# Second attention of a two-layer block: paired score maxima, alternating row groups, sums into x on GpSimd

## The diff under test

The maxima are taken for two PSUM banks at once (`unit_max`, 64 operations in place of 128). The two kinds of scores are issued alternately, matmul by matmul, in opposite row groups (`scores`). The expert outputs of batch 1 (tiles 2 and 3) are combined on VectorE ahead of the first maxima, those of batches 2 and 3 on GpSimd, tile by tile, as four products and four sums each. The query splits of those batches move to GpSimd as well. The negation of the maxima moves to ScalarE. The attention's output is added into x on GpSimd, with tanh of the gate multiplied into the values once instead. The attention output has one PSUM bank instead of two, and the transposes share bank 7. The diff is cut; the bodies of the functions that it replaces stand in the kernel above.

```diff
...
             o_rec = scope.enter_context(nc.sbuf_tensor("o_rec", [P, 2, QH], F32))
-            o_tok = scope.enter_context(nc.sbuf_tensor("o_tok", [P, 2, QH, HD], F32))
+            o_tok = scope.enter_context(nc.sbuf_tensor("o_tok", [P, 2, 2, QH, HD], F32))
         yb = sb("yb", [P, YRING, D])
...
         NSTEP = NB * STEPS
-        STATS_AT, APPLY_AT = {0: 1}, {1: 1}
-        SPLIT_AT = {1: 2, 3: 3}
-        QFLIP_AT = {2: 4, 3: 5, 5: 6, 7: 7}
+        STATS_AT, APPLY_AT, COMBINE_AT, SPLIT_AT = {}, {}, {7: 5}, {}
+        QFLIP_AT = {4: 4, 6: 5, 9: 6, 12: 7}
         for nb in range(2, NB):
             at = (nb - 2) * STEPS
-            STATS_AT[at + 6], APPLY_AT[at + 8] = nb, nb
-            SPLIT_AT[at + 13], SPLIT_AT[at + 17] = 2 * nb, 2 * nb + 1
+            if nb > 2:
+                COMBINE_AT[at + 3], COMBINE_AT[at + 7] = 2 * nb, 2 * nb + 1
+            STATS_AT[at + 13], APPLY_AT[at + 14] = nb, nb
+            SPLIT_AT[at + 15], SPLIT_AT[at + 16] = 2 * nb, 2 * nb + 1
             for k in range(4):
-                QFLIP_AT[at + (15, 17, 19, 21)[k]] = 4 * nb + k
...
+        QBANK = (4, 5, 6, 4)
         D_STATS, D_APPLY, D_FLIP, D_LOGITS, D_STATS2, D_APPLY2, D_ROUTE = 4, 6, 8, 9, 9, 11, 10
...
                                  neg_mT[G * jj:G * (jj + 1), mq % 2, :].bitcast(F32)).then_inc(mrow_in, 16)
-                if mq in (2, 3):
-                    load_y(2 * mq)
-                    load_y(2 * mq + 1)
+                if mq == 4:
+                    load_y(6)
+                    load_y(7)
             for c in (2, 3):
...
+            adds = [0]
+            def combine(n):
+                pool.wait_ge(yk_in[n % 2], 16 * (n // 2 + 1))
+                pool.wait_ge(x_done[1], n)
+                for k in range(TOP0):
+                    y = yk[:, n % 2, k]
+                    pool.tensor_tensor(y, y, weight_of[:, n, k:k + 1].broadcast_to([P, D]), ALU.mult).then_inc(pool_chain, 1)
+                adds[0] += TOP0
+                for k in range(TOP0):
+                    pool.wait_ge(pool_chain, 1 + adds[0])
+                    ins = pool.tensor_tensor(x[:, n], yk[:, n % 2, k], x[:, n], ALU.add)
+                    if k == TOP0 - 1:
+                        ins.then_inc(x_done[1], 1)
+                    else:
+                        ins.then_inc(pool_chain, 1)
+                        adds[0] += 1
+            def q_split(n):
+                q8 = xn[:, n].rearrange("p (j g d) -> p j g d", g=G, d=HD)
+                buf = q_tok[:, n % 2]
+                pool.wait_ge(xn_ready, NT + n + 1)
+                pool.wait_ge(qT_ready, 4 * (n // 2))
+                pool.tensor_copy(buf[:, :, :, 0:8].bitcast(F32R), q8).then_inc(qtok_ready, 1)
+                pool.wait_ge(qtok_ready, 3 * n + 1)
+                pool.tensor_tensor(buf[:, :, :, 8:16], q8, buf[:, :, :, 0:8], ALU.subtract).then_inc(qtok_ready, 1)
+                pool.tensor_copy(buf[:, :, :, 16:24], buf[:, :, :, 0:8]).then_inc(qtok_ready, 1)
+            def add_o(qi):
+                b, q = qi // 4, qi % 4
+                xs = x[:, 2 * b:2 * b + 2, q * QH * HD:(q + 1) * QH * HD]
+                pool.wait_ge(ot_read, qi + 1)
+                pool.tensor_tensor(xs, o_tok[:, qi % 2].rearrange("p s i d -> p s (i d)"), xs, ALU.add).then_inc(o_added, 1)
+            pool.wait_ge(v_set, 1)
+            pool.wait_ge(tanh_done, 1)
+            pool.tensor_scalar(v1[:, :, :, 0:HD], v1[:, :, :, 0:HD], tanh_g[:, 1:2], None, ALU.mult).then_inc(v_set, 1)
             ln_rstd(6, (0, 1))
             ln_rstd(7, (2, 3))
+            q_split(2)
+            q_split(3)
+            combine(4)
             for step in range(NSTEP):
                 b, k = step // STEPS, step % STEPS
-                if step in STATS_AT and step:
+                if step in COMBINE_AT:
+                    combine(COMBINE_AT[step])
+                if step in STATS_AT:
                     ln_rstd(6 + STATS_AT[step], (2 * STATS_AT[step], 2 * STATS_AT[step] + 1))
+                if step in SPLIT_AT:
+                    q_split(SPLIT_AT[step])
+                if step % 4 == 2 and step > 4:
+                    add_o(step // 4 - 1)
                 if b == NB - 1 and k in (D_STATS, D_STATS + 1):
...
                                    ALU.subtract).then_inc(actlo_done, 1)
+            add_o(4 * NB - 1)
             w_low(0, 0)
...
                     sc.wait_ge(ot_ready, qi - 1)
-                sc.activation(oq[:, qi % 2], bank[6 + qi % 2], ACT.Copy).then_inc(oq_saved, 1)
+                sc.activation(oq[:, qi % 2], bank[6], ACT.Copy).then_inc(oq_saved, 1)
             sc.activation(coef[:, 0:1], half_pow[:, 0:1], ACT.Exp).then_inc(exp_loaded, 1)
...
                 sc.activation(act_hi[:, h], nonlin[:, h], ACT.Copy).then_inc(acthi_done, 1)
+            def save_max(mq):
+                sc.wait_ge(mT_ready, mq + 1)
+                if mq >= 2:
+                    sc.wait_ge(mrow_in, 32 * (mq - 1))
+                sc.activation(neg_mT[:, mq % 2], bank[7][0:QH, 0:S], ACT.Copy, scale=-1.0).then_inc(mT_saved, 1)
             for u in range(4):
                 q_save(u)
+            save_max(0)
             for step in range(NSTEP):
...
                     q_save(QFLIP_AT[step])
-                if step % 4 == 1 and step > 4:
+                if step % 4 == 1 and step // 4 + 1 < 4 * NB:
+                    save_max(step // 4 + 1)
+                if step % 4 == 0 and step:
                     save_oq(step // 4 - 1)
...
+            def s_wait(pr):
+                b, jp, st = pr // 16, pr // 4 % 4, pr // 2 % 2
+                pe.wait_ge(qT_saved, 4 * b + 2 * (jp // 2) + st + 1)
+                if pr >= 2:
+                    pe.wait_ge(max_done, pr - 1)
+            def s_one(pr, m):
+                b, jp, st, gp = pr // 16, pr // 4 % 4, pr // 2 % 2, pr % 2
+                jj, gi = m // 2, m % 2
+                g, j = 2 * gp + gi, 2 * jp + jj
+                last = pe.matmul(bank[2 * (pr % 2) + gi][:, jj * S:(jj + 1) * S],
+                                 qS[32 * g:32 * g + 32, j, (2 * b + st) * P:(2 * b + st + 1) * P],
+                                 kS[32 * g:32 * g + 32, j, b * S:(b + 1) * S], start=True, stop=True)
+                if m == 3:
+                    last.then_inc(s_ready, 1)
+            def s_mm(pr):
+                s_wait(pr)
+                for m in range(4):
+                    s_one(pr, m)
...
+            def st_wait(step):
+                if step == 0:
+                    pe.wait_ge(qT_saved, 4)
                 if step % 4 == 0:
...
                     pe.wait_ge(exp_done, step)
...
+            def st_one(step, m):
+                b, q, gp, tc = step // STEPS, step // 4 % 4, step % 2, step // 2 % 2
+                jj, gi = m // 2, m % 2
+                g, j = 2 * gp + gi, 2 * q + jj
+                last = pe.matmul(bank[4 + gi][:, jj * S:(jj + 1) * S],
+                                 kS[32 * g:32 * g + 32, j, b * S + tc * P:b * S + (tc + 1) * P],
+                                 qS[32 * g:32 * g + 32, j, b * S:(b + 1) * S], start=True, stop=True)
+                if m == 3:
+                    last.then_inc(st_ready, 1)
+            def scores(step, pr):
+                st_wait(step)
+                if pr < NSTEP:
+                    s_wait(pr)
+                for m in range(4):
+                    st_one(step, m)
+                    if pr < NSTEP:
+                        s_one(pr, m)
             def av_mm(step):
-                b, q, gp, tc = step // STEPS, step // 4 % 4, step // 2 % 2, step % 2
+                b, q, gp, tc = step // STEPS, step // 4 % 4, step % 2, step // 2 % 2
                 qi = step // 4
...
                     pe.wait_ge(v_cleared, 2)
-                    pe.wait_ge(v_set, 1)
-                if step % 4 == 0 and qi >= 2:
-                    pe.wait_ge(oq_saved, qi - 1)
+                    pe.wait_ge(v_set, 2)
+                if step % 4 == 0 and qi:
+                    pe.wait_ge(oq_saved, qi)
                 for jj in range(2):
...
                         at = QW * (2 * jj + gi)
-                        last = pe.matmul(bank[6 + qi % 2][at:at + QW, gp * S:(gp + 1) * S],
+                        last = pe.matmul(bank[6][at:at + QW, gp * S:(gp + 1) * S],
                                          v1[:, 2 * b + tc, 2 * q + jj], ex[:, step % 3, 2 * gi + jj, :],
...
                 q_flip(u)
-            for gs in range(8):
-                s_mm(gs)
+            for pr in range(4):
+                s_mm(pr)
             max_flip(0)
-            for gs in range(8, 15):
-                s_mm(gs)
-            st_mm(0)
-            for gs in range(15, 16):
-                s_mm(gs)
+            for pr in range(4, 7):
+                s_mm(pr)
             for step in range(NSTEP):
                 b, k = step // STEPS, step % STEPS
-                if step:
-                    st_mm(step)
-                ahead = 8 * (step // 4 + 2) + 2 * (step % 4)
```

(111 more changed lines are left out.)

## What the kernel has to compute

```python
x = x + tanh(g_xattn[0]) * L0_xattn(layernorm(x), ctx, W_k, b_k, gamma, beta)
x = x + tanh(g_ffn[0])   * L0_ffn(layernorm(x), ...)   # 32 experts, top 4, plus 16 small chunks
x = x + tanh(g_xattn[1]) * L1_xattn(layernorm(x), ctx, ctx)
x = x + tanh(g_ffn[1])   * L1_ffn(layernorm(x), ...)   # 32 experts, top 6, shared expert

def L1_xattn(q, k, v):          # q: 4 x 256 x 256, k = v = ctx: 4 x 256 x 64
    # 32 query heads over 8 key heads (4 to a group), head width 8
    scores = einsum('bkgsd,bktd->bkgst', qh, kh) / sqrt(8)
    weights = softmax(scores, axis=-1)
    return einsum('bkgst,bktd->bkgsd', weights, vh)
```

## Where the time went without the edit

| | before |
|---|---|
| median of 3 runs | 687.9 us |
| profiled execution, its time | 684.79 us |
| its span | 683.0 us |
| TensorE busy | 609.6 us (89%) |
| VectorE busy | 433.1 us (63%) |
| ScalarE busy | 217.0 us (32%) |
| GpSimd busy | 217.9 us (32%) |
| TensorE's mean granted clock | 0.863 of full |

### Profiler output for the unedited kernel

The page is one execution under the profiler, slowest core; times in us unless marked ns, Lnnn a source line. Parts: engine busy times, 40 slices in busy tenths (PEclk is TensorE's granted clock), DMA queues, the critical chain, the costliest instruction groups (busy, mean ns, idle before and its releaser), DMA issues.

```text
span 683.0 us, 11580 instructions
## 1 busy us (share of the span) xinstructions
PE 609.6 (89%) x3741; PEld 466.9 (68%) x3741; DVE 433.1 (63%) x1078; ACT 217.0 (32%) x427; POOL 217.9 (32%) x225
## 2 busy tenths in 40 slices
PE   7678699999999999177798898887899999999996
PEld 3477588888888888153344454444589999888896
DVE  5875632222222222378768778964788888888887
ACT  2562133333333333123446357653411111111110
POOL 1216756666666664300000000002222222222220
PEclk9855589999999999755658569976999999999999
DMA  9937022222223332310210000000143444433442
GB/s 331 432 168 247 21 80 87 92 86 87 91 85 88 91 85 64 121 57 1 64 62 2 2 1 3 3 1 15 57 145 132 141 136 133 138 135 134 137 135 77
DMA packets 25893, 67.80 MB, mean 99 GB/s; under 512 B 4763, under 2 KB 12475, under 8 KB 25084
## 3 DMA queue, kind: packets, MB, share of 16 engines
q1 hardware_dynamic: 17996, 49.75, 20.5%
q0 software_dynamic: 6048, 16.52, 8.5%
q10 hardware_dynamic: 1808, 0.98, 0.6%
HBM read 56.63 MB, written 10.49 MB: 98 GB/s over the span
## 4 chain that ended last, share of the span: by engine, by line
PE 77%; DVE 12%; ACT 5%; DMA 2%; issue 2%; POOL 1%; SPq 0%; DVEq 0%; ACTq 0%
PE psum L963 14%; PE psum L991 13%; PE psum L729 11%; PE psum L911 8%; PE psum L904 8%; PE psum L1135 4%; PE psum L1115 4%; PE psum L930 4%; PE psum L932 4%; ACT ex L692 3%; DVE row_max L1578 3%; DVE x L1460 2%; PE psum L1089 2%; PE psum L875 2%; DMA router<-in_router 1%
## 5 line engine op out<-in xcount | busy, mean ns | idle before, releaser
L380 POOL TENSOR_TENSOR w_lo<-w_raw,w_hi 128x512 fp32r<-128x512 f32 x34 | 53.2, 1565 | 149.8 <-ACT w_hi L527 149.8
L1578 DVE TENSOR_REDUCE row_max<-psum 128x2 f32<-128x512 f32 x128 | 81.4, 684 | 21.8 <-PE psum L1089 21.7
L692 ACT ACTIVATE ex<-psum 128x1024 f32<-128x1024 f32 x64 | 65.5, 1024 | 65.6 <-PE psum L1115 64.5
L409 POOL DMA_INDIRECT ys_scratch<-yb,to_row x63 | 62.2, 987 | 55.1 <-ACT yb L640 53.2
L1449 DVE COPY actT<-psum 128x256 f32<-128x256 f32 x63 | 26.7, 424 | 80.3 <-PE psum L729 80.3
L527 ACT ACTIVATE w_hi<-w_raw 128x512 fp32r<-128x512 f32 x34 | 21.5, 632 | 154.5 <-PE psum L991 154.5
L375 POOL TENSOR_TENSOR rstd<-var,half_pow 128x2 f32<-128x2 f32 (+1 forms) x14 | 10.4, 742 | 188.4 <-DVE var L1223 188.4
L403 POOL DMA_INDIRECT xg<-xs_scratch,from_row x63 | 61.6, 978 | 21.8 <-issue 18.0
L911 PE MATMUL psum<-w_c,xTb 128*128 x252 | 65.7, 384 | 0.0
L904 PE MATMUL psum<-w_e,xTb 128*128 x252 | 58.1, 354 | 0.9 <-ACT xTb L625 0.6
L1089 PE MATMUL psum<-kS,qS 32*128 32x256 f32 x256 | 45.5, 388 | 14.8 <-DVE row_max L1578 14.7
(11 more groups left out here) (208 smaller groups left out, 1206.0 us busy)
## 6 DMA issues: line engine op xcount, KB each, us to landing
cwB<-cw_scratch SPq DMA_DIRECT2D x31, 512.0 KB, 3.8
w_e<-in_we SPq DMA_DIRECT2D x4, 2560.0 KB, 20.9
w_raw<-in_w SPq DMA_DIRECT2D x34, 256.0 KB, 3.7
w_c<-in_wc SPq DMA_DIRECT2D x2, 3072.0 KB, 24.3
yk<-ys_scratch SPq DMA_DIRECT2D x8, 512.0 KB, 4.0
xs_scratch<-xn SPq DMA_DIRECT2D x1, 1024.0 KB, 13.5
out_x<-x SPq DMA_DIRECT2D x4, 256.0 KB, 2.4
xg<-xs_scratch,from_row POOLq DMA_INDIRECT x63, 3.4
```

What stands on the lines that cost most here:

```text
L409: pool.indirect_dma_start(ys_d, bass.IndirectOffsetOnAxis(to_row[:, b:b + 1], 0), yb[:, b % YRING], None).then_inc(y_out[b % YRING], 16)
L692: sc.activation(ex[:, step % 3], psum[:, 4:6, :].rearrange("p g (j s) -> p (g j) s", j=2), ACT.Exp, scale=SCORE_SCALE).then_inc(exp_done, 1)
L1578: ve.tensor_reduce(row_max[:, 2 * b + st, 2 * jp:2 * jp + 2, g], bank[gs % 3].rearrange("p (j t) -> p j t", j=2), AX.X, ALU.max).then_inc( ...
```

## Expected

In the second attention, VectorE's sums were said to pause TensorE, with half clock behind; at full clock the exponential-to-scores loop sets the pace. Gains of 10, 8, 2 and 2 us less 1 to 2 gave about 21: 667 us, 654 to 682.

## Measured

New time over old: 0.9591, so faster.

| | before | after |
|---|---|---|
| median | 688.9 us (686.6 to 690.8, 4 runs) | 665.7 us (660.2 to 673.3, 4 runs) |
| profiled execution | 684.79 us | 660.21 us |
| its span | 683.0 us | 658.4 us |
| TensorE's mean granted clock | 0.863 | 0.907 |
| first to last exponential | 155.7 us | 123.8 us |

The ratio of after to before is 0.9591, with a 95% interval of 0.9535 to 0.9646. The executions of one kernel differ with the clock that they happen to get (19 later ones of the kernel before took 674.2 to 693.5 us), so each ratio compares only executions near the fastest of their kernel, while the medians hold all. Four executions before and four after therefore fix the size of the gain less well than the interval suggests: beside the median of those 19, 688.7 us, the gain is again 23 us, but the fastest of them and the fastest after are only 14.0 us apart.

A forecast was written before the change was run, and what follows sets the result against it.

The forecast's parts named there:

- Two pauses go: Second attention: later sums go to GpSimd, so two TensorE pauses vanish, twice 7 us less the hidden step, some 10 us.
- The sum of the second batch (tiles 2 and 3), moved ahead of the first maxima: Start of the second attention: this sum stays on VectorE, now before the first maxima; claimed no gain.
- The clock rises once, some 25 us into the loop, and stays: Second attention, if no pause follows: about 10 more of the first 31 steps take 1.75 instead of 2.5 us, 8 us.
- Alternating row groups: Second attention: both kinds of scores overlap in every step, not half; 0.2 us a step at low clock, 2 us.
- VectorE relieved by paired maxima and moved copies: Second attention: one maximum over two banks instead of two of 684 ns, and moved copies; perhaps 2 us in last batch.
- What the change costs: Second attention loop: 16 small copies added on ScalarE, with GpSimd's last sum, cost 1 to 2 us.

## Afterwards

### Why the prediction was right, and where it was not

**The main cause.** VectorE no longer sums expert outputs while TensorE waits for maxima, and with those three pauses goes the half clock behind them. The loop of 64 steps, from its first exponential (0) to its last (63), fell from 155.7 to 123.8 us. Two traces size the parts. With the pauses kept in place but filled with matmuls that nothing reads, the loop of the kernel before took 138.4 us, 17.3 us less: that is the clock's share, in one execution of each; the medians of that trial differ by 13.1 us (671.7 and 684.7). From 138.4 to the 123.8 us of the changed kernel are 14.6 us: the pauses of 8.2, 8.2 and 7.6 us, each above a step of 1.8 us, are 18.6 us, and 4 us were given back. And with the sums of batches 2 and 3 moved to GpSimd and nothing else of the change, the kernel before took 666.4 us, against 688.7 for the original on the same chip; the whole change took 665.7 us against 688.9. With those sums put back on VectorE in the changed kernel, it took 674.9 us.

**Two pauses go, 10 us.** Right in size: the exponentials around the two sums were 7.6 and 7.5 us apart, and 1.6 to 2.1 us apart are usual now. The pause was read a little too long: TensorE was said to stand from 329.2 to 336.1 us, but 329.2 is where the chain of waits passes to VectorE, and TensorE had matmuls until 331.7 us and waited 4.4 us. In all, its wait for maxima, 12.6 us in three long pieces, became 2.2 us in short ones.

**The sum of the second batch (tiles 2 and 3), moved ahead of the first maxima, "no gain".** Wrong. The prediction let the loop begin at about 317 us, but its first exponential starts at 306.3 us, and between exponentials 2 and 3 this sum stopped the loop for 7.8 us (311.15 to 318.99 us). In front of the first maxima it now runs from 297.2 to 301.1 us, while TensorE transposes the queries, and the maxima start no later against the statistics ahead of them: 8.5 us behind them after, 8.4 before. The chain of waits of the kernel after shows it, `bn` being the statistics and `x` the sum:

```profile
292.62 0.76 DVE bn L1297 x2
...
297.17 0.41 DVE x L1542
...
300.60 0.48 DVE x L1542
301.08 4.54 DVE row_max L1660 x4
```

From exponential 0 to 3 it took 12.7 us before and 6.1 after: 6.6 us that the forecast's sum did not have. No run moved this sum alone.

**The clock rises once, some 25 us into the loop, and stays, 8 us.** Right in kind, too small in size. It rose at 317 us, 7 us into the loop, and held to about 410. The clock's share, measured with the pauses filled, is 17 us. The 25 us were read behind the pauses of the old loop and do not carry over: with the sums of batches 2 and 3 put back on VectorE in the changed kernel, the clock was back 5 to 6 us behind each pause, but rose only at 340 us, 30 us into the loop. So part of the forecast's success here is luck of the execution.

**Alternating row groups, 0.2 us a step.** The size held at the half clock: 0.17 us a step, from 26.2 us in the old and 24.7 us in the new order for the same nine steps. Whether the order also bears on the clock stays open. With the old score order put back into the changed kernel the median was 688.7 us, from 666.6 to 707.0, and in the longest the clock stood at 0.50 for 132 us with no long pause in it. But the kernel before with its later sums moved holds 1.00 in the old order, with TensorE busy 70.1 of 77 us; and with the old order and matmuls that nothing reads ahead of the loop, four executions of the changed kernel took 663.8 to 684.7 us: the slowest fell to 0.50 at 325 us for 80 us, while the fastest had a mean clock of 0.912, as the changed kernel has (0.907). The low clock was seen in one execution of each of the two kernels, the longest; the others were not profiled.

**VectorE relieved by paired maxima and moved copies, 2 us in the last batch.** Wrong: from exponential 48 to 63 it took 33.0 us before and 32.9 after.

**What the change costs, "1 to 2 us" for ScalarE's small copies and GpSimd's last sum.** Too small, and the cost lay elsewhere. At the full clock the changed loop goes from exponential 32 to 48 in 29.9 us. The old one takes 28.2 to 28.3 us in the three trials on it that had the full clock there (later sums on GpSimd, one pause filled, three pauses filled). That is 1.6 us a batch. The chain of the changed kernel shows a step from 358.24 us (exponential 25) to 361.09 (26), 2.85 us where the steps beside it take 1.63:

```profile
358.28 1.24 DVE row_max L1660
359.51 0.72 issue
360.23 0.38 PE psum L790 x2
360.61 0.31 PE psum L1193
```

The transposes of the maxima and of a later batch's queries now fall into the same step (9, 25, 41) and share bank 7; at steps 6, 22 and 38 it is the attention's output and the queries, 2.95 us. Every eighth step from 4 to 44 takes 2.1 us; there the values' matmuls wait for the copy of their one output bank (4.8 us in 6 waits). That these waits are the cause is read from the trace; no run moved those transposes or gave the bank back.

**The sum.** A gain of 21 us, to 667 us, was forecast. The loop gained 32.0 us, stretches outside it took back 7.3 us in the profiled execution, and the median came to 665.7 us. That this lies so near the forecast is partly luck: the clock (17 us for 8) and the first sum (6.6 us for none) gave more, and the last batch, the costs of the loop and the stretches outside gave less.

The Trainium skill, page "TensorE: Matmul & The Clock Gate", section "What's actually happening", says that "the default state is throttled, and activity releases the throttle". The run with three filled pauses agrees: the clock rose from 0.50 to 1.00 at about 313 us, while its first pause was being filled. The slowest run with the old score order in the changed kernel does not, if activity is read as the busy time of the profile: TensorE was busy for 123.8 of 132 us, and the clock stayed at 0.50.

### What to carry to other kernels

A pause of a few microseconds on TensorE can cost twice: its own length, and the half clock behind it, which lasted 5 to 6 us in one loop here and 25 to 34 us in another. Look at the granted clock of the stretch behind each pause before you size a change, and try filling the pause with matmuls that nothing reads: it tells the two costs apart. Read the start of the loop as closely as its middle; the third pause stood there. If the clock varies between executions, judge single steps between equal clocks, and trust a median of few runs only to the spread that the clock gives.

### What the runs showed of the hardware

- A high busy time need not bring the clock up: TensorE was busy 123.8 of 132 us at 0.50 in one execution with the old order of the score matmuls, and 77.1 of 81 us in one of another kernel with that order. In the changed kernel the clock held 1.00 with TensorE busy 28.3 of 36 us (371 to 407 us).
- The clock can fall without a long pause: at about 325 us in one run (2.27 of 3 us busy), not to return for 80 us, and from 342 to 345 us in another (3.00 of 3 us busy).
- The same instructions on TensorE, in loops that began at 310.5 and 310.4 us, got the full clock at 317 us in one execution and at 340 us in another; the kernel before ran from 674.2 to 693.5 us in 19 executions.
- The clock rose from 0.50 to 1.00 at about 313 us while matmuls of 512 columns over all 128 rows filled the first pause, and it stayed at 1.00 through all filled pauses; behind pauses of the same length that were not filled it was 0.50.
